# A graph-attention layer on one core: where the products of biases and weights are computed

## What was changed

"uw" stays in the first part for head 0 only, and so does "turn" (after head 1's A); "vs" and "rows" go. For heads 1 to 3 (and for all four heads of Wlin) the weights are loaded a second time, by GpSimd's DMA queue, during the Q' of heads 0, 1 and 2: four, three and three matrices ("units"), two buffers in turn. VectorE multiplies a unit's four 128x512 chunks by the bias columns, one dependent instruction after another (8 for Wlin, which has two biases; 4 for the others), GpSimd adds the result over the partitions with a partition_all_reduce, and VectorE picks the diagonal out to get a column. In VectorE's order this stands ahead of the low half of A ("a_lo"), for which TensorE waits at the end of Q'. The 24 matmuls and 10 transposes for r move from before Q' into the first head's G. bskip and blin are added to y before the last head, with the bv row, by a second instruction a tile. In the first part, ScalarE takes a round's logarithm ahead of the round's splits and other work. VectorE's loop over the first three heads is unrolled, and so is TensorE's first head.

```diff
@@ -106,12 +107,12 @@
     for h in range(H):
         if h:
             items += [(("M", h, m), 12) for m in range(KT)]
-        items += [(("uw", h, 0), 16)] + [(("A", h, m), 12) for m in range(KT)]
-        items += [(("vs", h, 0), 8), (("turn", h, 0), 2)] + ([(("dots", 0, 0), 1)] if h == 1 else [])
-        items += [(("B", h, 0), 12)]
-        if h == H - 1:
-            items += [(("rows", 0, 0), 4), (("rows", 1, 0), 4)]
-        items += [(("B", h, m), 12) for m in range(1, KT)]
+        if h == 0:
+            items += [(("uw", 0, 0), 16)]
+        items += [(("A", h, m), 12) for m in range(KT)]
+        if h == 1:
+            items += [(("turn", 0, 0), 2), (("dots", 0, 0), 1)]
+        items += [(("B", h, m), 12) for m in range(KT)]
     return items
@@ -144,7 +145,7 @@
 def last_user(n):
     m, h = LOADS[n]
-    return ("uw", h, 0) if m in (QM, KM) else ("A", h, KT - 1) if m == VM else ("B", h, KT - 1)
+    return (("M", h, KT - 1) if h else ("uw", 0, 0)) if m in (QM, KM) else ("A", h, KT - 1) if m == VM else ("B", h, KT - 1)
@@ -393,14 +393,8 @@
                     last = nc.scalar.copy(o_parts[kind][:, m, :], bank[:, :])
                 elif kind == "uw":
                     last = nc.scalar.copy(uw_rows[:, :], bank[0:4, :])
-                elif kind == "vs":
-                    if h == 0:
-                        act.wait_ge(pad_done, 3)
-                    last = nc.scalar.copy(vs_rows[32 * h:32 * h + 4, :], bank[0:4, :])
                 elif kind == "dots":
                     last = nc.scalar.copy(keep["bqbk"][:, :], bank[:, 0:H])
-                elif kind == "rows":
-                    last = nc.scalar.copy(keep["s_row" if h else "v_row"][:, :], bank[:, :])
                 else:
                     last = nc.scalar.copy(keep["uw"][:, :, h:h + 1].rearrange("p (k m) a -> p k (m a)", k=2),
                                           bank[:, 0:2 * KT].rearrange("p (m k) -> p k m", k=2))
@@ -421,6 +415,12 @@
                 take(item)
             act.wait_ge(tiny_done, 1)
             for r in range(ROUNDS):
+                act.wait_ge(win_done, r + 1)
+                if r >= LOG_SLOTS:
+                    act.wait_ge(logs_stored[r % LOG_SLOTS], 16 * (r // LOG_SLOTS))
+                nc.scalar.activation(logs[r % LOG_SLOTS][:, :, :].rearrange("p k c -> p (k c)"),
+                                     wbank[r % 2][:, 0:KW * SB], ACT.Ln, bias=tiny[:, :], scale=COUNT_SCALE
+                                     ).then_inc(logs_done, 1)
                 for n, at in enumerate(HI_AT):
                     if at == r:
                         split_hi(n)
@@ -436,12 +436,6 @@
                     act.wait_ge(m_back, 16)
                     wait_last_use(act, loaded(KM, H - 1))
                     nc.scalar.copy(keep["m_hi"][:, :, :], keep["m_raw"][:, :, :]).then_inc(m_back_hi, 1)
-                act.wait_ge(win_done, r + 1)
-                if r >= LOG_SLOTS:
-                    act.wait_ge(logs_stored[r % LOG_SLOTS], 16 * (r // LOG_SLOTS))
-                nc.scalar.activation(logs[r % LOG_SLOTS][:, :, :].rearrange("p k c -> p (k c)"),
-                                     wbank[r % 2][:, 0:KW * SB], ACT.Ln, bias=tiny[:, :], scale=COUNT_SCALE
-                                     ).then_inc(logs_done, 1)
                 for item in WORK[r + 1]:
                     take(item)
...
@@ -717,15 +709,9 @@
                     pe.wait_ge(bias_ready, 1)
                     bias_rows(out, h, 0, KM, True, False)
                     last = bias_rows(out, h, 1, QM, False, True)
-                elif kind == "vs":
-                    last = bias_rows(out, h, 2, LM, True, True)
                 elif kind == "dots":
                     pe.wait_ge(picks_ready, 1)
                     last = nc.tensor.matmul(out[:, 0:H], ones[:, :], bkq4[:, :], start=True, stop=True)
-                elif kind == "rows":
-                    pe.wait_ge(prod_free, banked(("vs", H - 1, 0)) + 1)
-                    pe.wait_ge(row_in, 16)
-                    last = nc.tensor.matmul(out[:, :], (pick_s if h else pick_v)[:, :], vs_rows[:, :], start=True, stop=True)
                 else:
                     pe.wait_ge(picks_ready, 1)
                     pe.wait_ge(prod_free, banked(("uw", h, 0)) + 1)
...
@@ -876,6 +874,13 @@
         SOON = 6
+        BIAS_WORK = [[(QM, 1), (QM, 2), (QM, 3), (KM, 1)], [(KM, 2), (LM, 0), (LM, 1)], [(KM, 3), (LM, 2), (LM, 3)]]
+        UNITS = [unit for units in BIAS_WORK for unit in units]
+        rows = {0: late_rows[:, 0, :], 1: probs[:, 0:D], 2: probs[:, D:2 * D], 3: late_rows[:, 1, :],
+                4: late_rows[:, 0, :], 7: late_rows[:, 0, :]}
         def use(h, i):
             return START + W * h + i // 2
@@ -938,13 +943,43 @@
                 pool.wait_ge(marks["stored"]["A"][m], 16 * H)
             nc.gpsimd.memset(q[:, :, N:NP], 0.0).then_inc(q_padded, 1)
             nc.gpsimd.memset(probs[:, N:NP], 0.0).then_inc(p_padded, 1)
+            def load_again(i):
+                m, head = UNITS[i]
+                pool.dma_start(w_again[i % 2][:, :, :], io[NAMES[m]][head]).then_inc(again_in[i % 2], 16)
+            def add_rows(out, terms):
+                nc.gpsimd.partition_all_reduce(out, terms, P, RADD).then_inc(summed, 1)
+            unit = sums = 0
             for h in range(H):
-
                 if h > 0:
                     pool.wait_ge(w_done[1], done(h - 1, 11))
                     pool.dma_start(keep["m_raw"][:, :, :], dram["M"][h]).then_inc(m_in, 16)
                 pool.wait_ge(w_done[1], done(h - 1, 21) if h else START)
                 pool.dma_start(keep["a_raw"][:, :, :], dram["A"][h]).then_inc(a_in, 16)
+                if h == len(BIAS_WORK):
+                    break
+                pool.wait_ge(pt_used, NG + NG * NT * h)
+                end = unit + len(BIAS_WORK[h])
+                load_again(unit)
+                load_again(unit + 1)
+                while unit < end:
+                    m, head = UNITS[unit]
+                    pool.wait_ge(multiplied, unit + 1)
+                    if m != LM:
+                        add_rows(rows[unit], w_sums[unit % 2][:, :])
+                        sums += 1
+                        pool.wait_ge(summed, sums)
+                    if unit + 2 < end:
+                        load_again(unit + 2)
+                    unit += 1
+            for row in ("v_row", "s_row"):
+                add_rows(keep[row][:, :], keep[row][:, :])
+                sums += 1
+                pool.wait_ge(summed, sums)
+                pool.sem_inc(row_done, 1)
             pool.wait_ge(w_done[1], done(H - 1, 21))
@@ -1015,29 +1050,13 @@
             pe.wait_ge(marks["logs_done"], ROUNDS)
             for s in range(NT):
...
                 pe.wait_ge(ht_lo, s + 1)
                 rows_times(s, s, s // 2, s == 0)
                 if s + 2 < NT:
                     turn_h(s + 2)
-            pe.wait_ge(r_out, 1)
...
             pe.wait_ge(marks["m_back_lo"], 1)
             pe.sem_inc(m_ready, 1)
-            with pe.Fori(0, H) as h:
-
+            def first_products(h):
                 pe.wait_ge(m_ready, h + 1)
                 for m in range(KT):
                     for c, (a, b) in enumerate(CH_N):
@@ -1070,6 +1091,36 @@
                 for k in range(1, 4):
                     apply(h, t + k, n + k, k % 2)
...
+            first_products(0)
+            rows_of_g(0, 0, 2)
+            rows_of_biases()
+            rows_of_g(0, 2, 4)
+            turn_rows()
+            rows_of_g(0, 4, NT // 2)
+            pe.wait_ge(r_ready, 1)
+            tiles(0)
+            with pe.Fori(1, H) as h:
+                first_products(h)
+                rows_of_g(h, 0, NT // 2)
+                tiles(h)
         def scalar(act):
             def q_hi(t, n, a):
                 nc.scalar.copy(qt_r[a][0][:, :, :], q[:, :, bass.ds(t * P, P)]).then_inc(qt_hi, 1)
...
                 act.wait_ge(u_done, h + 1)
@@ -1275,38 +1325,95 @@
                                         h_r[0][:, :, t * P:(t + 1) * P].bitcast(F32), ALU.subtract).then_inc(ht_lo, 1)
             for s in range(NT):
-                if s == NT - 1:
-                    dve.wait_ge(r_done, 1)
-                    nc.vector.tensor_copy(probs[0:2 * H, 0:N], sps[0][0:2 * H, 0:N]).then_inc(r_out, 1)
-
                 dve.wait_ge(w_done[s % 2], s // 2 + 1)
-                nc.vector.tensor_tensor(y[:, s, :], wps[s % 2][:, :], keep["s_row"][:, :], ALU.add
-                                        ).then_inc(w_free[s % 2], 1)
+                nc.vector.tensor_copy(y[:, s, :], wps[s % 2][:, :]).then_inc(w_free[s % 2], 1)
                 if s + 2 < NT:
                     h_lo(s + 2)
...
             dve.wait_ge(p_padded, 1)
-            def start_head(h):
+            def multiply(i):
+                m, head = UNITS[i]
+                dve.wait_ge(again_in[i % 2], 16 * (i // 2) + 16)
+                w = w_again[i % 2]
+                if (m, head) == (LM, 0):
```

(129 more changed lines are left out.)

25 lines of the change are left out of this document (7 added, 18 removed).

## The program it belongs to

```python
h = jnp.maximum(_layernorm(x), 0.0)
q = (h @ Wq + bq).reshape(n, H, 512)          # k, v likewise
alpha = jnp.einsum('ehc,ehc->eh', q[dst], k[src]) / np.sqrt(512)
ex = jnp.exp(alpha - segment_max(alpha, dst)[dst])
attn = ex / segment_sum(ex, dst)[dst]
agg = segment_sum(attn[:, :, None] * v[src], dst).reshape(n, H * 512)
x_attn = agg + h @ Wskip + bskip
y = x_attn @ Wlin + blin + x_attn[:, :512]
return x + gamma * (y - mean) / sqrt(var + 1e-5) + beta
```

## Baseline

| | |
|---|---|
| median of 3 runs | 1042.33 us (1041.81 to 1043.93) |
| the profiled execution's own time, and its span | 1043.95 us, 1042.2 us |
| granted TensorE clock, mean | 0.993 |
| TensorE busy | 1025.2 us (98%), 5178 matmuls |
| VectorE busy | 562.6 us (54%) |
| ScalarE busy | 321.4 us (31%) |
| GpSimd busy | 55.9 us (5%) |
| DMA | 105.07 MB, mean 101 GB/s |
| first part (edge counts and folding) | 0 to about 222 us |
| first head's Q' | about 256 to 288 us |

### Its profile

The page is one execution under the profiler, slowest core; times in us unless marked ns, Lnnn a source line. Parts: engine busy times, 40 slices in busy tenths (PEclk is TensorE's granted clock), DMA queues, the critical chain, the costliest instruction groups (busy, mean ns, idle before and its releaser), DMA issues.

```text
span 1042.2 us, 15454 instructions
## 1 busy us (share of the span) xinstructions
PE 1025.2 (98%) x5178; PEld 829.5 (80%) x5178; DVE 562.6 (54%) x967; ACT 321.4 (31%) x460; POOL 55.9 (5%) x132
## 2 busy tenths in 40 slices
PE   8998999999999999999999999999999999999997
PEld 5676877777888888888888888888888888888886
DVE  6697977663125555622355545034555542366667
ACT  5434354431322222233222223322222232222342
POOL 1000000000000000000000000000000000050130
PEclk9998999999999999999999999999999999999999
DMA  8547463530114233311232333013332400343324
GB/s 308 191 152 249 140 193 102 145 98 6 41 43 133 85 96 80 108 38 40 84 106 85 89 92 82 0 65 115 99 91 84 118 6 0 119 129 100 99 78 146
DMA packets 76493, 105.07 MB, mean 101 GB/s; under 512 B 8303, under 2 KB 59753, under 8 KB 73126
## 3 DMA queue, kind: packets, MB, share of 16 engines
q1 hardware_dynamic: 51574, 81.31, 26.0%
q10 hardware_dynamic: 23184, 13.38, 4.9%
q0 software_dynamic: 1696, 9.90, 2.7%
HBM read 60.97 MB, written 17.38 MB: 75 GB/s over the span
## 4 chain that ended last, share of the span: by engine, by line
PE 83%; DVE 6%; DVEq 5%; issue 3%; DMA 2%; SPq 0%; ACT 0%; POOL 0%; ACTq 0%
PE wps L83 17%; PE wps L84 17%; PE wps L85 16%; PE sps L84 9%; PE sps L85 9%; PE sps L83 9%; DVEq L570 2%; DVEq L569 2%; DMA log_counts<-log_round 1%; PE wbank L792 1%; DVE hot_col L584 1%; PE prod L83 1%; DVE w_lo L467 1%; PE prod L84 1%; PE prod L85 1%
## 5 line engine op out<-in xcount | busy, mean ns | idle before, releaser
L84 PE MATMUL sps<-hT_lo,qt_hi 128*128 128x512 f32 (+1 forms) x480 | 168.8, 352 | 0.0
L85 PE MATMUL sps<-hT_hi,qt_lo 128*128 128x512 f32 (+1 forms) x480 | 168.4, 351 | 0.0
L83 PE MATMUL sps<-hT_hi,qt_hi 128*128 128x512 f32 (+1 forms) x480 | 168.2, 350 | 0.0
L83 PE MATMUL wps<-g_hi,pt_hi 128*128 128x512 f32 (+1 forms) x400 | 159.1, 398 | 0.9 <-DVE pt_lo L1229 0.9
L84 PE MATMUL wps<-g_lo,pt_hi 128*128 128x512 f32 (+1 forms) x400 | 156.5, 391 | 0.0
L85 PE MATMUL wps<-g_hi,pt_lo 128*128 128x512 f32 (+1 forms) x400 | 156.0, 390 | 0.0
L1201 DVE CUSTOM_DVE_ANT_0 sps<-sps,logs_in 128x1250 f32<-128x1250 f32 x40 | 58.7, 1468 | 151.6 <-PE sps L85 150.5
L1095 ACT CAST pt_hi<-by_col 128x640 fp32r<-128x640 f32 x80 | 57.8, 727 | 178.1 <-DMA by_col<-blocks 154.1
L1213 DVE STREAM_TRANSPOSE blocks<-probs 128x640 f32<-128x640 f32 x80 | 101.8, 1304 | 13.8 <-ACT probs L1080 12.5
L83 PEld LDWEIGHTS sps<-hT_hi,qt_hi 128*128 128x128 f32 x480 | 90.6, 189 | 14.4
L84 PEld LDWEIGHTS sps<-hT_lo,qt_hi 128*128 128x128 f32 x480 | 90.7, 189 | 14.0
(11 more groups left out here) (235 smaller groups left out, 1470.3 us busy)
## 6 DMA issues: line engine op xcount, KB each, us to landing
logs_in<-log_counts SPq DMA_DIRECT2D x40, 625.0 KB, 3.8
by_col<-blocks SPq DMA_DIRECT2D x160, 80.0 KB, 2.3
by_col<-blocks ACTq DMA_DIRECT2D x160, 80.0 KB, 2.5
log_counts<-log_round SPq DMA_DIRECT2D x40, 157.0 KB, 3.1
raw<-in_Wv SPq DMA_DIRECT2D x4, 1024.0 KB, 7.0
raw<-in_Ws SPq DMA_DIRECT2D x4, 1024.0 KB, 6.3
M_all<-m_out SPq DMA_DIRECT2D x16, 256.0 KB, 6.2
A_all<-o_a SPq DMA_DIRECT2D x16, 256.0 KB, 4.7
```

Of the source, the lines that this page charges most:

```text
L83: nc.tensor.matmul(out, l_hi, r_hi, start=start, stop=False, skip_group_check=True)
L84: nc.tensor.matmul(out, l_hi, r_lo, start=False, stop=False, skip_group_check=True)
L85: return nc.tensor.matmul(out, l_lo, r_hi, start=False, stop=stop, skip_group_check=True)
```

## On the chip

Run time stayed within half a per cent, up by 0.41%.

The changed kernel took 1046.59 us (median of 8 runs, 1044.98 to 1050.18) against 1043.03 us (median of 8 runs, 1041.81 to 1044.48): ratio 1.0041, 95% interval 1.0026 to 1.0056. It is slower; the medians lie 3.6 us apart. The profiled execution of the changed kernel took 1045.77 us (span 1044.0), that of the kernel before 1043.95 us (span 1042.2), so the two traces show 1.8 of the 3.6 us.

The account below looks back on a forecast made before the run. TensorE and VectorE were taken as nearly balanced in the first part, and TensorE as never idle in the second. From 1042.3 us, -10 for the first part and +3 for stalls gave 1035 us, range 1023 to 1051.

Parts of the forecast that it names:

- the 10 forecast: First part: expected to end about 10 us earlier, since only part of the TensorE work removed shortens the path.
- 23.4 us: First part, TensorE work removed: three "uw" 11.1, four "vs" 7.5, three "turn" 2.9, two "rows" 1.9 us.
- the stretches in which the chain of waits ran through TensorE: First part, around 87 to 105 and 172 to 216 us: removed work counts whole, some 8.5 us in the latter.
- A price of 3 us: Second part, Q' of heads 0 to 2: stalls together 3 us; head 0 1 to 2 us late, others just in time.
- the strongest case against the forecast: Second part: 8 us reductions delay a_lo, 19 us of stalls against 10 gained give 1051 us; slower overall had chance 0.30.
- 29 us in the forecast: Head 0's Q': 8 + 3 + 2 x 3.6 + 5 + 3, then a_lo 2.3, against about 28 us of Q'.
- The moved products for r: Second part: matmuls for r, moved into the first head's G, were to cost the same as before.

## Looking back

### Why the prediction was wrong

The prediction was 1035 us (1023 to 1051) and faster; measured was 1046.59 against 1043.03 us, ratio 1.0041 (1.0026 to 1.0056), slower.

**The main cause.** The change came out slower because taking work from TensorE in the first part gave only about 1.5 us of the 10 forecast, and the additions to the second part cost 5.5 us. Why the first part gave so little: there TensorE and VectorE work through 80 windows of edges side by side, and a window costs VectorE about 1.9 us where nothing else runs on it, 1.14 us of it for its sequencer to load the window's two range numbers from memory. Taking 23.4 us from TensorE turned most of it into waiting for VectorE: TensorE's waits for one-hot matrices rose from 4.4 to 29.9 us, and the next phase (y, the product of h with B) began only 5.0 us earlier. With the range loads replaced by constants in both kernels those waits are gone, and the same removal brings y forward by 17.0 us and the whole time down by 10.9 us (1033.58 to 1022.67 us). Both kernels got the same edit, so this is shown of VectorE's work per window; the edit took out the loop around the matrices as well, and what the loads alone cost was not measured apart.

**What the removal is worth by itself: the step that failed.** With the second loads, products and reductions that the change adds to the heads left out, the kernel took 1041.06 us, 0.9985 of the kernel before (0.9973 to 0.9997), a gain of about 1.5 us. The prediction had a gain of 10 us there. It did say that only part of the 23.4 us counts, and it named VectorE's pace as the reason; but it took the stretches in which the chain of waits ran through TensorE and let the whole of TensorE's items in them count, without asking how far behind VectorE was in those same stretches. In the last of them, 172 to 216 us, TensorE's rounds with one product took 3.74 and 3.78 us, and two windows of VectorE at 1.87 are 3.74, before its masks. There was almost nothing to win: VectorE's last 14 windows take 26.1 us in either kernel.

**The end of the part.** TensorE did come to the end of its products 9.3 us earlier (213.5 instead of 222.8 us), close to the predicted 10. But y also needs the last logarithm's mask and store, which depend on the counts of the last round, and the last of these came only 6.4 us earlier. A stop of 4.7 us came up ahead of y, and the clock at 1.2 GHz (granted 0.50) for about 3 us behind it cost 1.2 us. The prediction treated the end of TensorE's work as the end of the part. Moving one more product behind the last round did not mend it: the ratio was 1.0038, and y started 2.2 us later. With the masks of the logarithms left out of the changed kernel the stop was 0.5 us, and y still came only 5.9 us ahead of the kernel before without masks.

**The second part.** A price of 3 us was forecast for stops at the end of a head's first step, Q' (the products with M), where TensorE waits for the low half of A (a_lo), which VectorE makes behind the products of the biases. This term was too small: it was 5.5 us, 4.0 us in the first head and 1.5 us for the clock that fell during that stop; the second and third head's Q' lost 0.3 us at most, close to the forecast. Without the loads, products and reductions the time fell by 5.5 us. The reduction took 3.2 to 3.7 us where 3.6 was estimated (5.3 us once, where it met a_lo), so the strongest case against the forecast, a reduction of 8 us, did not happen; the kernel became slower without it. In the first head the chain of loads, products and reductions up to a_lo had 29 us in the forecast and 31.9 in the trace: the products of the first matrix loaded again began at 259.56 us, 8.5 us behind the start of Q', where 8 was forecast, there were gaps between a product and its reduction (0.8 us at the first), and one multiplication was held for 1.0 us by a reduction.

**The moved products for r** (the second bias of the scores) cost 5.2 us in either place, as forecast. **The order of the logarithms** changed nothing that can be measured: with them put back behind the splits the ratio is 1.0040 against 1.0041.

**The sum.** Forecast -10 + 3 = -7 us. In the traces: -5.0 at y, +1.2 for the clock behind the stop, +5.5 in the first head, +0.1 later = +1.8 us. The rest of the 3.6 us lies between runs. The mean granted clock of the changed kernel's 8 runs is 0.987 (median); the kernel before has medians of 0.998 and 0.997 in the 20 and 8 runs measured beside the experiments (0.993 to 0.999), and its traced run, with 0.993, stands at the low end. The lower clock comes with the thinner first part: the median is 0.990 with the second part's additions left out, and 0.994 against 0.999 with constants in both kernels. How many of the remaining 1.8 us are due to it was not measured.

### What to carry to other kernels

When two engines go through the same rounds, compare the period of a round on each of them, sequencer time included, before counting what is taken from one: between 20 and 210 us of the kernel before, TensorE's busy share of 96% and VectorE's of 80% hid two periods of about 3.7 us. An engine that is relieved should be followed to the next thing that the phase behind it waits for, here the store of the last round; and work that is moved to where an engine has nothing to do still has a deadline, which is set by its longest chain (a load, a product, two reductions, another load and its product), not by its busy time.

### What the runs showed of the hardware

**A number loaded into a sequencer's register is dear.** Two such loads took 1.14 us of a window of about 1.9 us, and they show as neither busy time nor a wait, only as "DVEq" in the chain and as idle time "issue". They are hidden where VectorE runs a long instruction meanwhile: behind one of 2.28 us that began at 48.24 us, the next two windows' matrices started 1.03 us apart, as the two windows of every round did with constants. Without the loads and their loop (80 windows) the kernel before gained 9.9 us (ratio 0.9904).

**GpSimd's reduction and VectorE hold each other up.** VectorE's rows in the first Q', and GpSimd's rows (start us, us; the first VectorE row of each name is the plain case, and a reduction that met nothing took 3.2 us):

```profile
259.56 0.49 DVE L1352 TENSOR_SCALAR w_sums<-w_again,bias 128x512 f32<-128x512 f32 x1 [7.59 <-DMA w_again<-in_Wq]
260.08 2.33 DVE L1354 SCALAR_TENSOR_TENSOR w_sums<-w_again,bias,w_sums 128x512 f32<-128x512 f32 x3
...
263.08 4.18 DVE L1354 SCALAR_TENSOR_TENSOR w_sums<-w_again,bias,w_sums 128x512 f32<-128x512 f32 x3
...
276.62 1.51 DVE L1352 TENSOR_SCALAR w_sums<-w_again,bias 128x512 f32<-128x512 f32 x1 [1.16 <-DMA w_again<-in_Wk]
278.17 2.33 DVE L1354 SCALAR_TENSOR_TENSOR w_sums<-w_again,bias,w_sums 128x512 f32<-128x512 f32 x3
280.64 2.29 DVE L1402 TENSOR_TENSOR a_lo<-a_raw,a_hi 128x2048 fp32r<-128x2048 f32 x1
282.85 2.73 DVE L1367 TENSOR_TENSOR late_rows<-late_rows,ident 128x512 f32<-128x512 f32 x1
```

```profile
263.23 3.71 POOL L951 PARTITION_ALL_REDUCE late_rows<-w_sums  x1 [9.73 <-DVEq L1357]
...
275.62 3.23 POOL L951 PARTITION_ALL_REDUCE probs<-w_sums  x1 [3.55 <-DVEq L1357]
280.72 5.30 POOL L951 PARTITION_ALL_REDUCE late_rows<-w_sums  x1 [1.87 <-DVEq L1357]
```

The VectorE groups that start while a reduction runs, or just ahead of one, are 1.0 to 2.0 us longer (4.18 for 2.33, 1.51 for 0.49, 2.73 for the 0.69 that the same instruction takes alone), except the one that started at 278.17 us, 0.7 us before the reduction's end; and the reduction that started 0.08 us after a_lo took 5.30 us instead of 3.2. The Trainium skill (SBUF — State Buffer, section "Who interferes with whom") says that a VectorE instruction with two SBUF inputs contends with a GpSimd instruction that reads SBUF, and that the ports they share are an exclusive lock, for which the order of issue decides who waits. The order agrees with a_lo, which came first while the reduction was late. But VectorE was held for at most 2.0 us of a reduction of 3.2 us or more, and the instruction held at 276.62 us, which has one tensor as input and not two, ended 0.7 us before the reduction did: here the hold did not last for the whole reduction.

**Short stops cost more than themselves.** Behind stops of 4.7 and 3.9 us the matmuls started every 0.43 us instead of 0.23 for about 3 us (granted clock 0.50). With one more product behind the last round the stop was 2.5 us, and they fell to that rate after three matmuls; in the changed kernel with constants they kept 0.23 us behind a stop of 2.1 us. The Trainium skill (TensorE: Matmul & The Clock Gate, section "What's actually happening") describes this as the engine's clock going down to 1.2 GHz when it has been idle and back to 2.4 GHz under load. The rows agree, and give the price here: 1.2 and 1.5 us.
